# An audio tower on eight cores: third score tile ahead of turning the maxima, selector columns copied in the second stage, second clip's values taken later in a step

## The edit

In the first of each unit's four steps, `m3 e2` now stand ahead of `t` instead of behind it. The second clip's pieces on VectorE (key `l`) are taken before the fourth entry of a step instead of at its start. The ten selector copies in the first stage become four whole ones on ScalarE in the stage "sparse", after the squares of the second clip, and the wait for them moves from VectorE's late set-up to TensorE's first turn in "ffn0".

```diff
@@ -540,7 +540,6 @@
         LATER_STEP = {"tok": 5, "l1": 0}
 
         POWER_STEP = 9
-        SPREADS = [(0, 0, 4), (1, 0, 4), (1, 4, 8), (2, 0, 3), (2, 3, 6), (2, 6, 8), (3, 0, 4), (3, 4, 8), (3, 8, 12), (3, 12, 16)]
 
 
         STACKS = {
@@ -558,8 +557,8 @@
             return [jt for jt in range(it + 1) if (jt % 2 == 0) == (engine == "dve")]
 
         ORDER = {
-            "tok": ("e0 m1 m2 e3 t m3 e2 m0 e1 w", "e0 m1 m2 e3 w m3 e2 o m0 e1", "e0 m1 m2 e3 s m3 e2 m0 e1 w", "e0 m1 m2 e3 w m3 e2 m0 e1"),
-            "l1": ("e0 m1 m2 e3 t m3 e2 m0 e1 w", "e0 m1 m2 e3 w m3 e2 o m0 e1", "c e0 m1 m2 e3 s m3 e2 m0 e1 w", "e0 m1 m2 e3 w m3 e2 m0 e1"),
+            "tok": ("e0 m1 m2 e3 m3 e2 t m0 e1 w", "e0 m1 m2 e3 w m3 e2 o m0 e1", "e0 m1 m2 e3 s m3 e2 m0 e1 w", "e0 m1 m2 e3 w m3 e2 m0 e1"),
+            "l1": ("e0 m1 m2 e3 m3 e2 t m0 e1 w", "e0 m1 m2 e3 w m3 e2 o m0 e1", "c e0 m1 m2 e3 s m3 e2 m0 e1 w", "e0 m1 m2 e3 w m3 e2 m0 e1"),
         }
         ORDER = {st: [order.split() for order in orders] for st, orders in ORDER.items()}
         LATE = dict(m=0, e=5, t=4, w=6, o=9, s=10, c=6)
@@ -598,7 +597,9 @@
                 if st == "tok" and "p" in do and step >= POWER_STEP:
                     do["p"](step - POWER_STEP)
 
-                for name, *strip_no in ORDER[st][step % 4]:
+                for at, (name, *strip_no) in enumerate(ORDER[st][step % 4]):
+                    if at == 3 and "l" in do and 0 <= step - LATER_STEP[st] < len(LATER[st]):
+                        do["l"](lanes[1], LATER[st][step - LATER_STEP[st]])
 
                     k = step - LATE[name]
                     if name in do and 0 <= k < 4 * units:
@@ -675,6 +676,7 @@
                 if st == "ffn0":
                     pe.wait_ge(placed, PLACED)
                     pe.wait_ge(*set_v.at("late"))
+                    pe.wait_ge(*set_a.at("sel"))
                 for t in range(NT):
                     twice = L.ahead[:, src * NT + t, :, :] if st == "tok" else L.twice[:, t, :, :]
                     c = 512 * (t // 2) + P * (t % 2)
@@ -1354,17 +1356,14 @@
                     copy(power[:, :], ps[0:NST, P:P + NST])
                     finish(act, copy(power_t[:, :], ps[0:NST, 2 * P:2 * P + NST]), pair, "power", k)
                     act.nop().then_inc(*power_ready.inc(k + 1))
-                elif k - DOUBLINGS < len(SPREADS):
-                    which, a, b = SPREADS[k - DOUBLINGS]
-                    if which == 0:
-                        i = copy(sel0[:, :, :].rearrange("p a (j d) -> p (a j) d", j=2), sel8s[:, 0:4].unsqueeze(2).broadcast_to([P, 4, 64]))
-                    elif which == 3:
-                        i = copy(sel3[:, a:b, :], sel16s[:, a:b].unsqueeze(2).broadcast_to([P, b - a, P]))
-                    else:
-                        i = copy((sel1 if which == 1 else sel2)[:, a:b, :],
-                                 sel8s[:, a:b].unsqueeze(2).broadcast_to([P, b - a, P if which == 1 else HID]))
-                    if k - DOUBLINGS + 1 == len(SPREADS):
-                        i.then_inc(*set_a.inc("sel"))
+
+            def spread_selectors():
+
+
+                copy(sel0[:, :, :].rearrange("p a (j d) -> p (a j) d", j=2), sel8s[:, 0:4].unsqueeze(2).broadcast_to([P, 4, 64]))
+                copy(sel1[:, :, :], sel8s[:, :].unsqueeze(2).broadcast_to([P, 8, P]))
+                copy(sel2[:, :, :], sel8s[:, :].unsqueeze(2).broadcast_to([P, 8, HID]))
+                copy(sel3[:, :, :], sel16s[:, :].unsqueeze(2).broadcast_to([P, 16, P])).then_inc(*set_a.inc("sel"))
 
             def layernorm_sums(L):
 
@@ -1587,6 +1586,7 @@
                         i = act.activation(L.hid[:, 7, t * P:(t + 1) * P], L.hid[:, 6, t * P:(t + 1) * P], ACT.Square,
                                            accum_out=L.stat[:, 0, t:t + 1])
                     i.then_inc(*act_rsp.inc(st, n, "square"))
+                    spread_selectors()
                 yield
                 act.wait_ge(*act_req.at(st, n, "soft"))
                 for t in range(NT):
@@ -2066,7 +2066,6 @@
 
 
                 dve.wait_ge(placed, PLACED)
-                dve.wait_ge(*set_a.at("sel"))
                 dve.wait_ge(*set_p.at("cleared"))
                 dve.wait_ge(doubled, DOUBLES)
                 start(dve.tensor_tensor(l3_bqs[:, :], l3_b[:, 0:1], l3_qscale[:, :], ALU.mult))
@@ -2264,7 +2263,7 @@
                     elif j == 5:
                         next(begun[0])
 
-                run_schedule(st, dict(h=lambda L, what: later(st, L, what), m=maxima,
+                run_schedule(st, dict(l=lambda L, what: later(st, L, what), m=maxima,
                                       c=own_part, s=normalise, n=next_stage))
                 attended(lanes[1])
                 advanced(begun[1], to - 1)
```

## The program it belongs to

```python
h = _L0_tok_ref(x, ...)                     # "tok": attention, softmax(q k^T) v by head
h = h + _L0_attn_ref(_layernorm(h), ...)    # "sparse"
h = h + _L0_ffn_ref(_layernorm(h), ...)     # "ffn0": 4 experts, top 2
h = h + _L1_attn_ref(_layernorm(h), ...)    # "l1": attention by head
h = h + _L1_ffn_ref(_layernorm(h), ...)     # "ffn1": 8 experts, top 2
...                                         # "l2", "causal", "ffn2", "l3", "ffn3"
```

## Where the time went without the edit

| what | value |
|---|---|
| median of 3 runs | 589.08 us (588.56 to 592.24) |
| profiled execution | 592.36 us, span 590.2 us on core 0 |
| spans of the cores | 582.6 to 590.2 us, granted TensorE clock 0.927 to 0.942 |
| PE busy | 508.2 us (86%) |
| DVE busy | 400.6 us (68%) |
| ACT busy | 294.0 us (50%) |
| POOL busy | 72.4 us (12%) |
| chain that ended last | PE 45%, DVE 18%, ACT 8%, issue 3%, POOL 2% |

### Its profile

One profiled execution on the slowest core, in us unless ns is written; L12 is line 12 of the kernel. 1 busy time (PEld: TensorE's weight loads), 2 busy tenths in 40 slices (PEclk: granted clock), 3 DMA queues, 4 the chain that ended last, 5 costly groups with the idle time before them and its releaser, 6 DMA issues.

```text
span 590.2 us, 8577 instructions; the slowest of 8 cores (582.6 to 590.2 us)
## 1 busy us (share of the span) xinstructions
PE 508.2 (86%) x2999; PEld 216.3 (37%) x2999; DVE 400.6 (68%) x1132; ACT 294.0 (50%) x678; POOL 72.4 (12%) x78
## 2 busy tenths in 40 slices
PE   8999999996979987898998779786778899787993
PEld 4533323232534541353222323333555422354321
DVE  7787899875569573469995457545555887657466
ACT  2798789885141414233778280611652442443640
POOL 6133000000160410060000001120001000100001
PEclk9879999998899997896999999978879799996998
DMA  8634767400000000044000000000000000000000
GB/s 217 177 99 113 205 77 95 109 1 2 0 1 1 1 1 1 0 108 107 1 2 1 1 1 0 2 0 2 1 0 2 1 1 1 1 0 2 0 1 18
DMA packets 21685, 19.96 MB, mean 34 GB/s; under 512 B 8811, under 2 KB 20843, under 8 KB 21259
## 3 DMA queue, kind: packets, MB, share of 16 engines
q1 hardware_dynamic: 21643, 19.42, 14.4%
HBM read 12.90 MB, written 6.51 MB: 33 GB/s over the span
## 4 chain that ended last, share of the span: by engine, by line
PE 45%; DVE 18%; ACT 8%; issue 3%; POOL 2%; DVEq 0%; POOLq 0%; ACTq 0%
PE pair L509 9%; DVE neg_t L2181 4%; PE pair L642 4%; PE pair L523 3%; PE heads_bank L1168 2%; PE heads_bank L1290 2%; PE pair L1078 2%; ACT prob_t L1514 2%; PE heads_bank L1172 2%; ACT arena L1718 2%; PE heads_bank L1195 2%; PE pair L1033 1%; PE heads_bank L829 1%; PE pair L681 1%; ACT arena L1325 1%
## 5 line engine op out<-in xcount | busy, mean ns | idle before, releaser
L2181 DVE TENSOR_REDUCE neg_t<-pair 128x1 f32<-128x512 f32 x167 | 106.5, 685 | 11.9 <-PE pair L793 8.8
L1438 ACT ACTIVATE prob_t<-pair 128x512 f32<-128x512 f32 x160 | 87.7, 610 | 12.9 <-PE pair L817 11.3
L1794 POOL TENSOR_TENSOR stat<-stat,minus_half 128x4 f32<-128x4 f32 (+1 forms) x24 | 27.1, 1130 | 450.1 <-DVE stat L2097 377.0
L642 PE MATMUL pair<-zeros_t 128*128 128x512 bf16 x264 | 66.1, 399 | 3.2 <-DVE neg_t L2181 2.5
L509 PE MATMUL pair<-xt,w_parts 64*128 64x512 f32 (+2 forms) x204 | 57.9, 686 | 7.9 <-ACT arena L1658 3.9
L2353 DVE TENSOR_TENSOR arena<-arena,pair 128x1024 f32<-128x1024 f32 (+1 forms) x38 | 44.5, 1190 | 25.8 <-PE pair L1078 24.7
L829 PE MATMUL heads_bank<-prob_t,arena 128*9 128x512 f32 x384 | 50.2, 595 | 4.0 <-ACT prob_t L1438 4.0
L817 PE MATMUL pair<-q_t,arena 64*128 64x512 bf16 x160 | 50.6, 383 | 2.9 <-ACT q_t L1325 0.6
L793 PE MATMUL pair<-arena 64*128 64x512 bf16 x140 | 43.5, 388 | 2.7 <-ACT prob_t L1438 2.0
L1325 ACT ACTIVATE xt<-pair 128x256 f32<-128x256 f32 x18 | 6.9, 385 | 71.4 <-PE pair L681 71.4
L642 PEld LDWEIGHTS pair<-zeros_t 128*128 128x128 bf16 x264 | 25.0, 101 | 34.9 <-issue 9.6
(11 more groups left out here) (414 smaller groups left out, 925.6 us busy)
## 6 DMA issues: line engine op xcount, KB each, us to landing
arena<-spread_rows SPq DMA_DIRECT2D x20, 192.0 KB, 3.6
skew<-kern SPq DMA_DIRECT2D x1, 2264.0 KB, 25.2
w_parts<-in_split SPq DMA_DIRECT2D x2, 1024.0 KB, 8.2
whole<-in_whole SPq DMA_DIRECT2D x1, 1866.5 KB, 10.4
spread_rows<-ahead SPq DMA_DIRECT2D x14, 128.0 KB, 2.6
scan_t<-skew SPq DMA_DIRECT2D x1, 1224.0 KB, 7.0
spread_rows<-ahead SPq DMA_DIRECT2D x6, 192.0 KB, 3.1
w_parts<-in_split SPq DMA_DIRECT2D x1, 960.0 KB, 10.4
```

What stands on the lines that cost most here:

```text
L642: pe.matmul(bank[:, 0:512], zeros_t[:, 0:P], zeros_t[:, :], start=True, stop=True)
L1438: act.activation(pb, pair.view_one(st, i, "e", jt, h), ACT.Exp).then_inc(*pair.free(st, i, "e", jt, h))
L1794: finish(pool, pool.tensor_tensor(L.stat[:, 3, a:b], L.stat[:, 2, a:b], minus_half[:, a:b], ALU.pow), rstd_ready, st, L.n, tag)
L2181: dve.tensor_reduce(neg_t[:, b, it, h:h + 1], ps, AX.X, ALU.max, negate=True).then_inc(*pair.free(st, i, "m", it, h))
```

## On the chip

Run time went up by 0.75%.

With the change the kernel takes 593.85 us, median of 13 runs (591.99 to 604.18), beside 589.25 us before in as many; the ratio is 1.0075, 95% interval 1.006 to 1.0089. It is slower by about 4.4 us. Ratios here leave out executions in which one die was disturbed, so a median can lie off its ratio.

What follows compares the result with a forecast made beforehand. In the long attention stages TensorE and VectorE were taken to limit each other through the seven score banks. From 589.1 us, 0.9 for two early boundaries and 0.1 for later values came off: 588.1 us, range 585.6 to 590.4.

Steps and rivals of the forecast that it cites:

- A usual boundary gains nothing: Usual unit boundary in the long attention stages: VectorE did not wait for the third tile, so having it earlier gains nothing.
- One reason given for it: At a late boundary, the last exponential tile's start at 103.41 us is held by the reduction that ends at 103.35.
- The reductions, put at two thirds of a step: Long attention stages: VectorE spends two thirds of a step on reductions, and also splits the maxima at a unit's end.
- Two early boundaries gain: Two early boundaries: VectorE waits 0.64 and 0.28 us for just the third tile, so at most 0.92 us is gained together.
- The strongest way to the other side: Turn takes banks ScalarE must free; ten boundaries each losing TensorE's existing 0.30 us wait would give 592.1 us; no separate chance.
- The selector copies fit: Ten copies, some 6.3 us, leave the first stage and fit ScalarE's 8.98 us hole in the sparse stage at no cost.
- The values moved by about their own length: Second clip's later values move VectorE's work of a few steps by about its own length, saving 0.1 us in all.

## Looking back

### Why the prediction was wrong

The kernel became slower by 0.75% (593.85 us beside 589.25 us, ratio 1.0075, interval 1.006 to 1.0089), where 588.1 us was forecast with 590.4 us as the upper bound. The main cause is double. With the third score tile ahead of the turn (`t`, which adds the split maxima to the queries at the boundary between two units), the turn takes a bank that ScalarE frees late at three boundaries of the first stage, "tok". And the second clip's values and own scores were moved out of waits of VectorE that cost nothing. Put back one at a time, the values at the start of a step left a ratio of 1.0033 (1.000 to 1.0065), the old tile order one of 1.0063 (1.0027 to 1.0099); with the moved selector copies alone it was 1.0007 (0.9974 to 1.004). The sizes below are intervals between the splits of the maxima of two units, counted from 0, which agree within 0.03 us between cores, but for one core in one interval.

Point by point:

- *A usual boundary gains nothing from the third tile coming earlier.* Right in the first stage: the intervals 4 to 5, 5 to 6 and 6 to 7 took 12.64, 12.20 and 12.20 us with the new order and with the old one, the selectors moved in both. It does not hold for the second unit of "l1", where at a granted clock of 0.79 the unit took 11.69 us with the new order and 12.00 us with the old one. One reason given for it is not in the timeline: the last exponential tile of the step was said to be held by the reduction that ends at 103.35 us, but its row has no wait, and the tile starts 0.22 us after the one ahead of it (103.19 to 103.41), at the pace of the tile before. The reductions, put at two thirds of a step, are 10.1 us of a unit of 12.64 us.
- *Two early boundaries gain VectorE's waits of 0.64 and 0.28 us for this tile, 0.9 us in the sum.* This step failed. At the first boundary the 0.64 us went, but a wait of 0.34 us for the fourth tile took its place, and the next split came no earlier (12.71 us beside 12.64 us). At the second the 0.28 us went too, but VectorE then waited 1.32 us for the fourth tile, which stands behind the turn. The step counted what the moved tile gains and did not ask which bank the turn takes once two tiles stand ahead of it. A tile takes the bank of the tile seven takes before. The turn's second bank was that of a tile of the step before (its last score tile, or its last exponential tile where the step starts with a further tile), and is now that of the step's own first exponential tile. ScalarE takes its instructions in order, and at this step it has the second clip's projections (two, 0.78 and 0.77 us) ahead of that exponential; TensorE stood 1.37 us. The order alone lengthened the intervals at three boundaries by 1.43, 0.34 and 0.33 us (17.66 from 16.23, 13.44 from 13.10, 12.86 from 12.53), the last two behind short copies of the kernel's powers. With the old order at just these three all of it was gone. And three copies put on ScalarE at other boundaries cost 1.42, 1.42 and 1.01 us with the tile ahead, 0.32, 0.31 and 0.00 us with the turn ahead.
- *The strongest way to the other side, a turn that takes banks which ScalarE must free, costs 0.30 us at each of ten boundaries.* The mechanism was right, its place and size were not: 2.1 us at three boundaries, nothing at the others of the first stage. It was priced with a wait for VectorE; ScalarE's instructions ahead of the exponential, 1.34 us at the first of the three, would have been the price.
- *The selector copies fit in ScalarE's idle stretch and cost nothing.* Right. They took 4.4 us of it and left 4.69 us; in the first stage 0.53 us was gained.
- *The values moved by about their own length save 0.1 us.* This step failed too, and no row stood behind its size: the sign was wrong. In the first stage they cost 0.87 us in one interval with the new order (18.53 from 17.66 us) and 0.88 us with the old (17.11 from 16.23 us), as TensorE waited twice for their bank, which stays full behind two reductions more. In the first unit of "l1" they cost 1.3 us (16.30 us beside 14.97 us, at granted clocks of 0.70 and 0.72): at the start of the step the 1.3 us of own scores lay in a wait for TensorE.

The first stage gives 2.69 us of the loss and the first unit of "l1" 1.33 us, 4.0 us of the 4.6 us between the medians. In the first stage the order costs 2.1 us and the values some 1.2 us (0.28 us of it in the interval 2 to 3), and the moved selectors give 0.5 us back. The other 0.6 us was not traced to a line.

The Trainium skill, "PSUM — Partial Sum Buffer", section "Engine vs sequencer instructions", says that the queues of ScalarE, VectorE and GpSimd are strictly first in, first out. The trace agrees: the exponential that the turn waited for started at 49.30 us, behind both projections ahead of it, which started at 47.96 and 48.63 us.

### What to carry to other kernels

When tiles rotate through a few buffers, moving a tile in the order gives another predecessor to the tiles that are moved, to those that they pass and to those that take these buffers next: write down whose read frees each buffer after the move, and what that reader has in its queue ahead of it. A boundary that looks like the others may have one more instruction in some reader's queue, so the list is to be made for the steps with extra work first. Work that starts a step on an engine which will wait anyway is free where it stands; put behind the wait it costs up to its length (here 1.3 us for own scores of 1.29 us, where TensorE's clock was low).

### What the runs showed of the hardware

The cost of the later values in "l1" went with the clock of TensorE. Seven cores with the change took 16.19 to 16.54 us for the first unit, at a mean granted clock of 0.69 to 0.70; core 4, at 0.93, took 14.65 us. Before, seven cores at 0.70 to 0.72 took 14.97 to 15.32 us, and core 1, at 0.96, took 14.53 us. So the lower clock is in both kernels and does not make the difference by itself: at about 0.7 the later values cost some 1.2 us, at 0.93 and above 0.1 us. On core 0 with the change the granted clock was 0.50 (the lower level, 1.2 GHz) from 265.00 to 268.65 us, and VectorE waited 1.69 us there for a score tile. On core 4 it was 1.00 (2.4 GHz) from 265.00 to 266.85 us, and VectorE took the same tile without a wait. Why core 4 was granted more, no run here shows.
